# Graph network kernel: dense steps of the last pairs of tiles placed closer together

**Profiler page.** The page is one execution under the profiler, slowest core; times in us unless marked ns, Lnnn a source line. Parts: engine busy times, 40 slices in busy tenths (PEclk is TensorE's granted clock), DMA queues, the critical chain, the costliest instruction groups (busy, mean ns, idle before and its releaser), DMA issues.

```text
span 5028.8 us, 67492 instructions
## 1 busy us (share of the span) xinstructions
PE 3674.9 (73%) x17277; PEld 2816.9 (56%) x17277; DVE 3651.0 (73%) x8530; ACT 2489.6 (50%) x5972; POOL 3615.5 (72%) x4003
## 2 busy tenths in 40 slices
PE   0787764667767676666767678888888888888886
PEld 0676553455545555555555456666666666666664
DVE  4899994666666666666666557777777777777776
ACT  0454224444444444444444356666666666666664
POOL 1567886777777777777777567777777777777774
PEclk9999996888898888989888889999999999999997
DMA  3231003445455555444554556565555665666555
GB/s 103 78 91 53 7 7 93 141 148 148 149 148 153 149 148 150 148 148 148 148 153 146 108 156 172 172 177 176 173 174 174 177 175 172 176 177 175 172 172 114
DMA packets 393065, 710.59 MB, mean 141 GB/s; under 512 B 77542, under 2 KB 233410, under 8 KB 392654
## 3 DMA queue, kind: packets, MB, share of 16 engines
q0 software_dynamic: 161104, 434.80, 31.0%
q1 hardware_dynamic: 231582, 271.44, 17.7%
HBM read 622.28 MB, written 85.27 MB: 141 GB/s over the span
## 4 chain that ended last, share of the span: by engine, by line
POOL 57%; issue 19%; PE 4%; DMA 3%; DVE 1%; ACT 1%; DVEq 0%; ACTq 0%; POOLq 0%
POOL arena L668 30%; POOL arena L680 26%; DMA arena<-d_p,tabS 2%; PE ps L1069 1%; PE ps L1098 1%; DMA arena<-d_t,tabD 1%; PE ps L1047 0%; DVE arena L1547 0%; PE ps L1035 0%; DVE big L1537 0%; PE ps L1080 0%; ACT tabE L900 0%; ACT arena L815 0%; POOL arena L660 0%; ACT tabE L887 0%
## 5 line engine op out<-in xcount | busy, mean ns | idle before, releaser
L680 POOL DMA_INDIRECT arena<-d_p,tabS x1628 | 1571.0, 965 | 548.5 <-issue 488.1
L668 POOL DMA_INDIRECT arena<-d_t,tabD x1628 | 1554.9, 955 | 509.4 <-issue 493.8
L1047 PE MATMUL ps<-arena 128*128 128x256 f32 x3256 | 999.9, 461 | 639.2 <-ACT arena L815 523.0
L815 ACT ACTIVATE arena<-arena,tabE 128x256 f32<-128x256 f32 x1628 | 693.4, 496 | 1034.2 <-DMA arena<-d_t,tabD 1034.0
L1047 PEld LDWEIGHTS ps<-arena 128*128 128x128 f32 x3256 | 706.3, 227 | 863.7 <-DVE big L1402 565.4
L1069 PE MATMUL ps<-arena 128*128 128x256 f32 x3256 | 870.4, 397 | 180.9 <-DVE big L1537 171.1
L1080 PE MATMUL ps<-big,tabE 128*128 x3256 | 809.1, 387 | 93.9 <-DVE arena L1547 82.5
L1537 DVE SCALAR_TENSOR_TENSOR big<-big,tabK,ps 128x256 f32 x1628 | 774.5, 476 | 93.7 <-DVE big L1537 83.1
L1402 DVE TENSOR_TENSOR big<-big,ps 128x256 f32 x1628 | 681.4, 419 | 200.9 <-DVE big L1402 191.4
L1069 PEld LDWEIGHTS ps<-arena 128*128 128x128 f32 x3256 | 595.2, 194 | 407.2 <-DVE big L1537 227.1
L915 ACT ACTIVATE arena<-arena 128x1024 f32<-128x1024 f32 x407 | 430.2, 1057 | 740.3 <-DVE arena L1547 740.1
(11 more groups left out here) (249 smaller groups left out, 4073.4 us busy)
## 6 DMA issues: line engine op xcount, KB each, us to landing
arena<-d_loc SPq DMA_DIRECT2D x407, 256.0 KB, 4.0
arena<-d_t,tabD POOLq DMA_INDIRECT x1628, 2.8
arena<-d_p,tabS POOLq DMA_INDIRECT x1628, 3.4
arena<-in_xT_dram SPq DMA_DIRECT2D x96, 256.0 KB, 3.6
d_t<-arena SPq DMA_DIRECT2D x49, 256.0 KB, 2.1
d_xp<-arena SPq DMA_DIRECT2D x49, 256.0 KB, 2.6
arena<-d_xp SPq DMA_DIRECT2D x49, 256.0 KB, 4.0
d_x<-arena SPq DMA_DIRECT2D x49, 256.0 KB, 2.6
```

Source lines behind the costliest of these rows:

```text
L668: e.indirect_dma_start(out=GB[g][:, k, :], out_offset=None, in_=d_t, in_offset=bass.IndirectOffsetOnAxis(ap=tabD[:, j, k:k + 1], axis=0)). ...
L680: e.indirect_dma_start(out=G1[j % 8][:, k, :], out_offset=None, in_=d_p, in_offset=bass.IndirectOffsetOnAxis(ap=tabS[:, j, k:k + 1], axis= ...
L815: a = e.activation(GB[q][:, k, :], GB[q][:, k, :], ACT.Copy, scale=tabE[:, j - 1, 1, k:k + 1])
L1047: m = e.matmul(PS[4 + 2 * q + k // 2][:, (k % 2) * 256:(k % 2) * 256 + 256], OH[q][:, k, :], GB[(g - 1) % 4][:, k, :], start=True, stop=True)
```

**Starting point.**

| what | value |
|---|---|
| median of 3 runs | 5031.49 us (5025.98 to 5047.4) |
| the profiled execution's time | 5030.4 us |
| its span | 5028.8 us |
| PE busy | 3674.9 us (73%) |
| DVE busy | 3651.0 us (73%) |
| ACT busy | 2489.6 us (50%) |
| POOL busy | 3615.5 us (72%) |
| chain that ended last | POOL 57%, issue 19%, PE 4% |

**Computes.**

```python
# layer 0
feat = relu(einsum('nd,ohdk->ohnk', x, W) + b)
att_s, att_n = leaky(feat[0] . a_self), leaky(feat[1] . a_neigh)
edge_w = (att_s[:, src] + att_n[:, dst]) * edge_weight
agg = segment_sum(edge_w * feat[1][:, dst, :], src)      # per head
x = layernorm(x + concat(norm(feat[0]), norm(agg)))
# layer 1
messages = relu(concat(x[src], x[dst]) @ W_msg + b_msg)
agg = segment_sum(messages, dst)
h = relu(concat(x, agg) @ W_upd + b_upd)
x = layernorm(x + (norm(h) * gamma + beta))
```

**Modification.** The steps of a pair are looked up in a table that says in which group each step is placed. For most pairs it is one step per group, as before. In the first stage, pair 44 has two steps per group from step 14 on, pair 45 from step 8 on, pair 46 from its first step, and pair 47 three per group. In the second stage this holds for pairs 45 (from step 8), 46 (two) and 47 (three). Pair 48, the last, keeps one step per group. By the table, pair 47 then ends at group 407 in the first stage and 407 in the second, and pair 48 starts at groups 408 and 410. In the second stage ScalarE's dense steps also move ahead of the Relu of the group, for all groups.

```diff
-def dense(g, first, steps):
+def placed(first, steps, hurry):
+    at = {}
     for p in range(NP):
-        if 0 <= g - first[p] < steps:
-            yield p, g - first[p]
+        start, per = hurry.get(p, (steps, 1))
+        for o in range(steps):
+            g = first[p] + (o if o < start else start + (o - start) // per)
+            at.setdefault(g, []).append((p, o))
+    return at
+
+AT_B = placed(FIRST_B, B_STEPS, {NP - 5: (14, 2), NP - 4: (8, 2), NP - 3: (0, 2), NP - 2: (0, 3)})
+AT_F = placed(FIRST_F, F_STEPS, {NP - 4: (8, 2), NP - 3: (0, 2), NP - 2: (0, 3)})
+
+def dense(g, at):
+    return at.get(g, ())
...
# the same edit in the loops of SP, ACT, PE and DVE, in both stages
-                for p, o in dense(g, FIRST_B, B_STEPS):
+                for p, o in dense(g, AT_B):
                     node(p, o)
...
# ScalarE, second stage
             for g in range(F_END):
                 if g + 1 < NG:
                     onehot(g + 1)
+                for p, o in dense(g, AT_F):
+                    node1(p, o)
                 if g < NG:
                     waitn(e, "f_m", 2 * (g + 1))
                     e.activation(G1[g % 8], G1[g % 8], ACT.Relu).then_inc(S("f_re"), 1)
-                for p, o in dense(g, FIRST_F, F_STEPS):
-                    node1(p, o)
```

**Predicted.** The prediction took GpSimd issuing gathers to bound the kernel, with only the gap between the stages and the final tail able to move. Its terms, 5031.5 - 11.8 + 3 - 2, gave about 5021 us, range 5009 to 5033.

**After the run.** About level: a run takes 0.34% less time than it did.

| | before | after |
|---|---|---|
| median | 5033.43 us (8 runs) | 5017.66 us (8 runs) |
| ratio, 95% interval | | 0.9966 [0.9950, 0.9981] |
| span of the profiled execution | 5028.8 us | 5010.1 us |
| POOL busy | 3615.5 us | 3610.1 us |
| DVE busy | 3651.0 us | 3635.9 us |

In a later comparison the same kernel had 5021.66 us against 5030.67: 9.0 us less by the medians, 8 us by the ratio (0.9984 [0.9973, 0.9996]). So the gain is 8 to 17 us.

What follows compares the result with a forecast made beforehand.

Steps and rivals of the forecast that it cites:

- What bounds the kernel, and that only the gap and the tail can move: Second stage: GpSimd issuing 1628 gathers bounds it, 2059 us; their number and spacing stay, only inter-stage gap and final tail move.
- The gap falls by 11.8 us, less 3 us of stalls from three steps in a group, to 44 us: GpSimd's 52.78 us wait between the stages: 11.8 us go with the predecessor finished before, 3 us return, leaving about 44.
- 3 us of stalls from three steps in a group: Before the gap's end: ScalarE and TensorE wait for each other in turn; slow-landing last groups hide most, 3 us come back.
- VectorE's 3.37 + 0.69 us and ScalarE's 7.7 us: Last pair's waits in the gap: VectorE idles for, then does, the predecessor's normalisation; ScalarE's square root waits behind matmuls and copies.
- The final tail, from the last gather to the end, gains 2 us: After the last gather: the predecessor's last normalisation of 1.09 us and a statistics step leave the way, by estimate 2 us.
- ScalarE's dense steps ahead of the Relu give nothing: Second stage: the new order uses time in which ScalarE waits for VectorE, GpSimd has buffer slack; gain taken as nothing.
- the rival that the late Relu leaves the gathers without free buffers (about 5060 us): Relu late in every group, some 0.08 us lost on each of 407 groups; slower by over 0.5% had chance 0.04.
- The sum: Whole kernel: 5031.5 - 11.8 + 3 - 2, about 5021 us, 0.2% less; chance of within 0.5% was 0.90.

**Why the prediction was right, and in which terms it was not.**

**The main cause.** The kernel became 15.8 us faster (5033.43 to 5017.66 us; 9.0 us in a second comparison), because one wait of GpSimd between the two stages became 13.9 us shorter (13.4 in the second trace of the changed kernel). GpSimd's gathers set the pace of both stages, and between the stages GpSimd waits until the last pair's product is stored. Before, the last pair's steps queued behind those of the pair before it, since each engine takes its instructions in the order of the program: its variance was ready at 2890.06 us, and ScalarE took the square root 7.7 us later, behind the predecessor's copies. With the earlier pairs finished ahead of the last sums, the time from the last sum to the first gather of the second stage falls from 33.9 to 18.85 us, and GpSimd's gap from 52.8 to 38.9 us. With the first stage's placement alone, everything else as before, the gap was 39.0 us and the kernel took 5024.43 us against 5032.20 (ratio 0.9977 [0.9963, 0.9990]); with that stage put back and the rest kept, the gap was 55.3 us and the time 5030.43 us (ratio 0.9991 [0.9980, 1.0002], no gain clear of the spread). The Trainium skill, "TensorE: Matmul & The Clock Gate", section "Step-by-step: what each phase is for", says that matmuls stay in program order and only weight loads are pulled ahead. The trace agrees as far as it goes: in the kernel before, the last pair's transposes start at 2902.43 us, behind the predecessor's last matmul at 2900.34 us. But what released them was ScalarE's scaling, which ended at 2902.29 us, so the queue that held the last pair there was ScalarE's.

**What bounds the kernel, and that only the gap and the tail can move.** Right as far as the traces can tell. Gathers and their spacing cost 2059 us in the second stage before and 2050 after. The 9 us between them did not come back: the same changed kernel, traced once more, had 2059 us again (1567.6 busy and 491.5 of issue). So no run shows that the change moved the gathers' pace.

**The gap falls by 11.8 us, less 3 us of stalls from three steps in a group, to 44 us.** Right in kind, both sizes off. From the last sum to the first gather 15.05 us went, not 11.8: the forecast counted VectorE's 3.37 + 0.69 us and ScalarE's 7.7 us and left out the predecessor's addition and statistics ahead of the last pair's first step (1.0 us), its small operations between the last pair's, and a wait of ScalarE behind the predecessor's last copy (2.7 us), while TensorE's clock of 1.2 GHz, not forecast, gave 1.3 us back. The stalls were 1.1 us, not 3 (0.4 to 1.7 us over four traces of this placement). With two steps per group for the pair before the last, the last sum came 1.9 us earlier after the last gather in the one trace of it, and the last pair lost 4.5 us to what was left beside it. The gap came to 38.9 us instead of 44.

**The final tail, from the last gather to the end, gains 2 us.** This step failed: it took 51.6 us before and 51.3 and 52.8 us in two traces of the changed kernel. The last pair's own chain gained 1.4 us (29.2 to 27.8 us from the last sum to the end), but the last sum came later after the last gather, by 1.0 us in one trace, 2.9 in the next, and 7.3 with the second stage alone changed. The forecast looked at the steps behind the last sum and not at what the closer placement does ahead of it. The load of the pair before the last is now issued behind an output store and wanted one group later; it landed 4.8 to 7.4 us after VectorE had come to it. With that one load issued two groups earlier the wait is gone, the last sum comes 22.2 us after the last gather as before, the tail takes 50.0 us (1.6 us less than before, near the forecast), and the kernel takes 5011.28 us where the changed kernel took 5021.66 and the kernel before 5030.67.

**ScalarE's dense steps ahead of the Relu give nothing, and the rival that the late Relu leaves the gathers without free buffers (about 5060 us).** The rival fell: with the order alone changed the gathers waited 5.8 us for buffers, against 7.6 before, and the time was 5026.90 us against 5032.20. That the order gives nothing is neither confirmed nor refuted (ratio 0.9994 [0.9985, 1.0003]).

**The sum.** 5021 us was forecast, 10.5 us less, and the measured median is 5017.66 us, 15.8 us less, 9.0 us less in the second comparison. The gap's gain was underestimated by 5.1 us (13.9 against 8.8), the tail's overestimated by 1.7 (0.3 against 2), or by more in the second trace. So the two errors went opposite ways, and that the total came near is in part luck. The traces' stretches add up to some 14 us; the medians say 15.8 and 9.0, and the runs do not separate these: the kernel before alone ran from 5019.92 to 5055.88 us.

**What to carry to other kernels.**

Where a stage waits for the last tile of the one before, look at what of the tiles before it is still in the queues of the in-order engines. The value of clearing it is read from the trace as the time from the last input to the store, less the same chain without its waits; count every instruction of the neighbour in it, not only the longest waits. When steps are packed closer, each prefetch must keep its distance in time from its use: give the loads a placement of their own, ahead of stores that wait for results. The run with the earlier load changed the distance in groups and the place in the queue at once, so it does not tell which of the two was worth more.

**What the runs showed of the hardware.**

The last gathers of each stage land more slowly than they are issued. GpSimd issues one each 1.25 us, so four in 5.0 us, but ScalarE's scalings at the end of the first stage start 7.4 and 7.5 us apart (2854.68, 2862.07 and 2869.61 us before), each behind a wait for the DMA of 3.6 to 5.6 us. At the end of the second stage VectorE's additions that need the rows start 7.1 to 7.3 us apart. The extra dense steps can hide in that room; by the first stage's last sums three steps a group cost 2 us at the most.

In the kernel before, two stretches near the end of the first stage. The last two numbers of a line are the busy share of the DMA engines and the GB/s that they moved; the one ahead of them is TensorE's granted clock, and ahead of it stand the busy us of PE, PEld (weight loads), DVE, ACT and POOL:

```profile
2800.00:2840.00 40.00, 28.34 (x97) 20.41 (x95) 24.28 (x61) 17.37 (x41) 30.25 (x33) 0.84 0.47 137
2850.00:2860.00 10.00, 6.65 (x18) 4.71 (x18) 2.92 (x7) 2.86 (x8) 6.81 (x7) 0.67 1.00 100
```

The DMA engines are busy for the whole of the second stretch and move less than in the first, and the gathers issued there land in 11.1 us (median), against 2.8 us over the stage. At the end of the second stage it is the same (0.59 and 175 GB/s over 4900 to 4940 us, 0.85 and 104 GB/s over 4960 to 4978 us). Why the packets take longer there stays open; GpSimd keeps its spacing all the same.

A load of 256 KB issued at the end of the second stage landed 6.3 and 6.8 us after its issue in the two traces of the changed kernel and 8.6 us with the second stage alone changed, against a median of 4.7 us for that load in the trace of before. The kernel before had a slower one yet, 12.1 us for the load of the last pair issued at 4978.74 us, and no engine waited for it, since it was wanted three groups later. The Trainium skill, "DMA: Bandwidth & Descriptors", section "Latency and other measured facts", gives HBM access as 0.2 us on average and 2 us at high load. No run here separates that from the time that the gathers' packets take on the same engines.
